# Delta-rule stage: squares of q with a padded selector, block-diagonal states, blank rows stored inside the slots

## The edit

- The squares of q: the selector becomes a row of zeros with two columns of ones in the middle, of which a window of 128 columns is taken as weights; the squares stream past it, and eight matmuls add into one bank as heads by tokens. VectorE copies that (`sums_q`), and at the slot's end one more matmul turns it to tokens by heads (`turn_squares`, a new use "sqt" in the ring).
- The state of two heads stands as two diagonal blocks of a 128 x 128 tile whose rest is zero, in a buffer of its own; `from_state` is 16 matmuls of 128 rows by 128 columns in place of 32 of 64 by 64, and takes its banks one by one. VectorE reads contiguous heads from them.
- In slot 1 two of the four taps of k1 are put ahead of `from_state`.
- SyncE stores the two blank tiles after levels 1 and 4 of the slot and not at once behind the decay rows.

```diff
+        names += ["sqt"]
         return names + ["ks.0", "ks.1", "qs.0", "qs.1"] * t + DVE_D
...
-        pick = sb("pick", [P, 2])
+        pick = sb("pick", [P, 2 * (PAIRS - 1) + P])
+        sums_q = sb("sums_q", [H0, P])
...
-        S = rb[:, :, :].rearrange("p h d -> p (h d)").bitcast(F32).rearrange("p (k d) -> p k d", d=D0)
+        S = sb("S", [P, PAIRS, P])
...
-                    for s in sendings:
+                    for s, level in zip(sendings, (1, 4)):
+                        lone_wait(sp, actb.full.sem, actb.full.at(b, actb.uses.at(t, f"t.{level}.0")), sp_passed)
                         blank_tile(sp, s, bass.ds(b * TPB + t, 1))
...
                 for pr in range(PAIRS):
-                    mm = pe.matmul(bk[:, 2 * pr:2 * pr + 2], sqT[:, pr, :], pick[:, :], start=True, stop=True)
+                    at = 2 * (PAIRS - 1 - pr)
+                    mm = pe.matmul(bk[:, 0:P], pick[:, at:at + P], sqT[:, pr, :], start=(pr == 0), stop=(pr == PAIRS - 1))
                 mm.then_inc(dveb.full.sem, 1)
+            def turn_squares(b, t):
+                dveb.was_done(pe, b, t, "sq") if t >= 0 else pe.wait_ge(dveb.done.sem, dveb.done.at(b, 1))
+                bk = dveb.fill(pe, b, "sqt")
+                pe.matmul(bk[:, 0:H0], sums_q[:, :], c["ident"][0:H0, 0:H0], start=True, stop=True
+                          ).then_inc(dveb.full.sem, 1)
...
-                taps(b, src, "k1", 0, 4)
+                done = 2 if t == 1 else 0
+                taps(b, src, "k1", done, 4 - done)
...
             def from_state(b, t, a, name):
-                if a == 0:
-                    actb.was_done(pe, b, t, "s.1")
-                banks = dveb.fill(pe, b, f"{name}.0", banks=2)
-                for i in range(8):
-                    for half, bk in enumerate(banks):
-                        hh = 2 * i + half
-                        mm = pe.matmul(bk[:, i * D0:(i + 1) * D0], kqT[rows(hh), hh // 2, a, :],
-                                       S[rows(hh), hh // 2, :], start=True, stop=True)
-                        if i == 7:
-                            mm.then_inc(dveb.full.sem, 1)
+                for half in range(2):
+                    if a == 0:
+                        actb.was_done(pe, b, t, f"s.{half}")
+                    bk = dveb.fill(pe, b, f"{name}.{half}")
+                    for i in range(4):
+                        pr = half * 4 + i
+                        mm = pe.matmul(bk[:, i * P:(i + 1) * P], kqT[:, pr, a, :], S[:, pr, :], start=True, stop=True)
+                    mm.then_inc(dveb.full.sem, 1)
...
+                    turn_squares(b, t)
                     if t == 1:
+                        taps(b, hT[t], "k1", 0, 2)
                         from_state(b, t, 0, "ks")
                         from_state(b, t, 1, "qs")
                     decayed(b, t)
...
-                                nc.scalar.activation(S[:, G * 4:G * 4 + 4, :],
-                                                     bk[:, 0:4 * D0].rearrange("p (a n) -> p a n", n=D0), ACT.Copy
-                                                     ).then_inc(actb.done.sem, 1)
+                                for half in range(2):
+                                    at = slice(half * D0, half * D0 + D0)
+                                    ins = nc.scalar.activation(S[at, G * 4:G * 4 + 4, at],
+                                                               bk[at, 0:4 * D0].rearrange("p (a n) -> p a n", n=D0),
+                                                               ACT.Copy)
+                                ins.then_inc(actb.done.sem, 1)
...
-            def squares_of_q(b, f):
+            def squares_of_q(b):
                 bk = dveb.empty(dve, b, "sq")
+                dve.tensor_copy(sums_q[:, :], bk[0:H0, 0:P]).then_inc(dveb.done.sem, 1)
+
+            def squares_by_token(b, f):
+                bk = dveb.empty(dve, b, "sqt")
                 dve.wait_ge(q_kept.sem, q_kept.at(b, f))
                 dve.tensor_copy(ss[:, 0, :], bk[:, 0:H0]).then_inc(dveb.done.sem, 1)
...
                             if (l, G) == (6, 1):
+                                squares_by_token(b, t + 1)
                                 sum_squares_o(b, t)
...
-                            hs = slice(half, None, 2)
+                            hs = slice(half * 8, half * 8 + 8)
                             bk = dveb.empty(dve, b, f"ks.{half}")
```

More of the change, by code:

```diff
@@ L688, in delta_attention @@
         dveb = NamedRing(ctx, nc, "to_dve", bank[6:8],
-                         Uses(["sq"] + DVE_D, [dve_slot(t) for t in range(U)],
+                         Uses(["sq", "sqt"] + DVE_D, [dve_slot(t) for t in range(U)],
                               [f"r{i}.{half}" for i in range(1, 5) for half in range(2)] + ["o.0", "o.1", "out"]))
@@ L993, in _ @@
             query_squares(0, 0)
+            turn_squares(0, -1)
             decayed(0, -1)
@@ L1237, in _ @@
             for zero in (hT[0][:, 0:TAPS - 1], x_all[:, N + 1:N + 3, :], hTz, mr[:, :, N:N + 2],
-                         gates["bias"][:, N, :], gates["dec"][:, turns, :]):
+                         gates["bias"][:, N, :], gates["dec"][:, turns, :], pick[:, :]):
                 pool.memset(zero, 0.0)
             pool.memset(rs[:, :, :, :], 1.0).then_inc(zeroed, 1)
-            for zero in (z2, v2, o):
+            for zero in (z2, v2, o, S):
                 last = pool.memset(zero[:, :, :], 0.0)
@@ L1280, in keep_q @@
             def keep_q(b, t):
-                lone_wait(pool, dveb.done.sem, dveb.done.at(b, dveb.uses.at(t, "sq") if t >= 0 else 1), pool_passed)
+                lone_wait(pool, dveb.done.sem, dveb.done.at(b, dveb.uses.at(t, "sqt") if t >= 0 else 2), pool_passed)
                 pool.tensor_scalar(rs[:, (t + 1) % TPB, 0, :], ss[:, 0, :], 1e-6 * D0, 1e-6 * D0 * 4e-6, ALU.mult, ALU.add
@@ L1433, in correct @@
                 ins.then_inc(dveb.done.sem, 1)
-            for a in range(2):
-                for half in range(2):
-                    dve.memset(pick[half * D0:(half + 1) * D0, a:a + 1], float(a == half))
+            for half in range(2):
+                at = 2 * (PAIRS - 1) + half
+                dve.memset(pick[half * D0:(half + 1) * D0, at:at + 1], 1.0)
             norm_h(0, 0, False)
@@ L1448, in _ @@
             silu_q(0, 0)
-            squares_of_q(0, 0)
+            squares_of_q(0)
+            squares_by_token(0, 0)
             scale_k(0, -1)
@@ L1480, in _ @@
                         if l == 5:
-                            squares_of_q(b, t + 1)
+                            squares_of_q(b)
                             silu(b, "z0", z2)
```

## The computation

```python
q, k, v = silu(conv4(x @ W_in)); z = x @ W_in[:, 3*KV:]
q = l2norm(q) * 64 ** -0.5; k = l2norm(k)
def step(S, inp):                       # over time, per head
    qt, kt, vt, gt, bt = inp
    S = S * exp(gt)
    pred = einsum('bhk,bhkv->bhv', kt, S)
    S = S + einsum('bhk,bhv->bhkv', kt, (vt - pred) * bt)
    return S, einsum('bhk,bhkv->bhv', qt, S)
y = norm_w * rmsnorm(y) * silu(z)
x = x + y @ W_o
```

## The kernel as it stood

| | |
|---|---|
| median of 3 runs | 7055.97 us (7048.7 to 7073.78) |
| profiled execution, its own time | 7079.48 us |
| its span in the profile | 7077.4 us |
| TensorE matmul busy | 6006.2 us (85%) |
| TensorE weight load busy | 4474.9 us (63%) |
| VectorE, ScalarE, GpSimd busy | 52%, 46%, 36% |
| mean granted TensorE clock | 0.917 of full |

### Its profile

How to read it: one execution, slowest core, us unless ns; L and a number is a source line. 1 busy time by engine, 2 the same in 40 slices (tenths; PEclk the granted TensorE clock), 3 DMA queues, 4 the chain that set the end, 5 groups by cost and what they waited for, 6 DMA issues and landing times. The chain is left out here.

```text
span 7077.4 us, 188914 instructions
## 1 busy us (share of the span) xinstructions
PE 6006.2 (85%) x68003; PEld 4474.9 (63%) x68004; DVE 3698.0 (52%) x7183; ACT 3271.5 (46%) x7090; POOL 2513.9 (36%) x2357
## 2 busy tenths in 40 slices
PE   5999999999999999999999999675888678886587
PEld 4666666666666666666666666463666456665486
DVE  5555554555555554554555554654444456665433
ACT  2555554555555554554555554142333244553165
POOL 5445444444444444444444443342000100002554
PEclk9999998999999998999999999897999889997588
DMA  3000000000000000000000000111000000001124
GB/s 97 16 18 20 20 14 20 18 16 20 20 14 20 18 15 20 14 20 20 14 20 20 20 14 14 37 47 42 0 0 0 2 1 0 0 0 31 37 59 120
DMA packets 99093, 159.13 MB, mean 22 GB/s; under 512 B 19972, under 2 KB 82244, under 8 KB 96068
## 3 DMA queue, kind: packets, MB, share of 16 engines
q1 hardware_dynamic: 76260, 121.44, 5.3%
q0 software_dynamic: 14080, 26.64, 1.1%
q10 hardware_dynamic: 8320, 4.19, 0.2%
HBM read 118.03 MB, written 104.87 MB: 31 GB/s over the span
## 5 line engine op out<-in xcount | busy, mean ns | idle before, releaser
L784 PE MATMUL bank<-wc,hT 128*128 128x512 f32 x2088 | 1156.8, 676 | 120.9 <-issue 107.6
L941 PE MATMUL bank<-X,kqe 128*128 128x64 f32 x6240 | 774.2, 277 | 75.2 <-DVE rb L1426 54.6
L941 PEld LDWEIGHTS bank<-X,kqe 128*128 128x128 f32 x6240 | 726.3, 192 | 99.2 <-DVE rb L1426 70.2
L1171 ACT ACTIVATE TT<-bank 128x512 bf16<-128x512 f32 x640 | 382.1, 597 | 731.7 <-PE bank L922 729.3
L784 PEld LDWEIGHTS bank<-wc,hT 128*128 128x128 f32 x2088 | 393.0, 212 | 448.9 <-issue 425.8
L1465 DVE TENSOR_TENSOR yb<-bank,masks 128x512 bf16<-128x512 f32 x768 | 527.3, 687 | 256.4 <-PE bank L904 248.0
L1405 DVE TENSOR_TENSOR kqe<-bank,ex 128x512 f32<-128x512 f32 x520 | 335.1, 686 | 337.7 <-PE bank L850 337.7
L1301 POOL TENSOR_SCALAR_AFFINE_SELECT kqe<-kqe 128x512 f32<-128x512 f32 x260 | 215.0, 827 | 817.2 <-DVE kqe L1405 817.2
L1268 POOL TENSOR_TENSOR qa<-qa,qt 128x512 f32<-128x512 f32 x390 | 486.3, 1268 | 34.8 <-POOL qt L1263 34.8
L1171 ACT ACTIVATE T<-bank 128x512 bf16<-128x512 f32 x640 | 348.9, 595 | 272.6 <-PE bank L915 270.6
L1126 ACT ACTIVATE ex<-bank,gate_bias_all 128x128 f32<-128x128 f32 x1040 | 290.0, 372 | 384.6 <-DVE kqe L1405 183.6
(11 more groups left out here) (526 smaller groups left out, 13338.5 us busy)
## 6 DMA issues: line engine op xcount, KB each, us to landing
sent_l0f<-blank_l0f SPq DMA_DIRECT2D x64, 528.0 KB
sent_l1m<-blank_l1m SPq DMA_DIRECT2D x64, 528.0 KB
xin<-sent_l1m SPq DMA_DIRECT2D x139, 66.0 KB
taken_l1m<-back_l1m SPq DMA_DIRECT2D x16, 512.0 KB, 8.7
xin<-sent_l0f SPq DMA_DIRECT2D x75, 66.0 KB
decay_sums<-decay_rows SPq DMA_DIRECT2D x264, 3.0 KB
cw_stage<-in_L_attn_conv_w_dram SPq DMA_DIRECT2D x4, 1024.0 KB, 6.2
out_dram<-x_sb ACTq DMA_DIRECT2D x8, 512.0 KB, 6.8
```

What stands on the lines that cost most here:

```text
L784: mm = pe.matmul(bk[:, :], src[:, j:j + P], w["wc"][:, j, at * 512:(at + 1) * 512], start=(j == 0), stop=(j == TAPS - 1))
L941: mm = pe.matmul(bk[:, i * D0:(i + 1) * D0], lhsT(hh), rhs(hh), start=True, stop=True)
L1171: nc.scalar.activation(dst, bk[:, :].rearrange("p (h a u) -> p h a u", h=8, u=1 << l), ACT.Copy).then_inc(actb.done.sem, 1)
```

## On the chip

Change in run time: -2.8%.

The changed kernel takes 6859.23 us, median of four runs (6851.76 to 6865.31), against 7058.95 us (7048.7 to 7073.78), now of four runs too: a ratio of 0.9715, 95% interval 0.9695 to 0.9735. The two profiled executions took 7079.48 and 6851.76 us. The last matmul of the delta stage's output projection starts at 4444.8 us before and at 4240.2 us after, so 204.6 us lie in the delta stage; the further 22.8 us between the two spans lie behind it, where the program is the same.

A forecast was written before the change was run, and what follows sets the result against it. TensorE, nearly always busy in the delta stage, pays waits and clock in full: 2.0 + 1.2 + 1.7 - 0.6 = 4.3 us a turn, 138 us over 32 turns, taken as 150 us for deeper falls; 6905 us, between 6815 and 7020.

The forecast's parts named there:

- The squares: Squares of q in the delta stage: 128 streamed columns cost about the same, keep the array active, return most of 2.0 us.
- the second turn of the sums: At each slot's end in the delta stage: costs about 0.3 us of TensorE a slot, 0.6 us a turn.
- The products with the state: Between ks and qs: block diagonals, half-by-half release and early taps remove stop and clock fall, 3.2 us; 1.2 us stays.
- a wait behind the early taps: Before the products of pairs: k1's two remaining taps must cover ScalarE; 2 us of new waiting charged.
- the jump's 3.4 us: Jump to the next turn: moving the blank stores mid-slot halves its cost, saving 1.7 us; the fall behind may stay.
- only two of the three falls in it were counted: In the turn read, clock halves after state products, after the jump and behind the squares; the jump's fall may stay.
- the terms of the forecast that count on clock: Per turn in the delta stage: 2.0 us behind the squares and 1.7 us behind the products with the state.
- The rival outcome: Delta stage: ScalarE wait and extra ring step bring clock falls, 3 us a turn above savings, 7150 us; slower 0.07.

## Review

### Why the prediction was right in direction and too small

The forecast was 6905 us (6815 to 7020), faster with 0.86; measured were 6859.23 us, a gain of 200 us where 150 us had been forecast.

**The main cause.** TensorE's clock falls to its lower level (1.2 GHz) far less often in the delta stage. Counted as (1 - granted clock) over the time from 200 to 4200 us, the "clock lost", the kernel before lost 226.1 us and the changed one loses 10.1 us. In the kernel before some 97 us of it lay behind the products with the state, 73 us behind the squares and 56 us at the jump. Three parts of the change hold the clock up. Put back to the old form one at a time, the squares with two columns cost 89.4 us of clock, the products on 64 rows and 64 columns 86.8 us, and the blank stores at the jump 37.4 us. That these come to 213.6 us, nearly the whole 216.0 us, is in part luck: with the old squares a good third of the 99.5 us lost lay behind the wait for ScalarE and the jump, and not behind the squares.

**The squares: mechanism and size right.** The forecast said that 128 streamed columns cost what two cost and keep the array active, worth 2.0 us a turn, and took 0.6 us off for the second turn of the sums. With the same weight loads and no second turn, the kernel with two columns took 6898.24 us and the one with 128 columns 6820.14 us; their delta stages ended 65.5 us apart, 2.05 us in each of 32 turns, beside 74 us of lost clock. The 16 records took 2.04 us with 128 columns and 1.94 us with two. The second turn was near its price: the kernel that sums by tokens at once, with the same 128 columns, ended its delta stage 10.7 us before the change although it lost 15.2 us more clock, an estimate of 26 us or 0.8 us a turn, which is two records of 0.39 us. Its whole time was 39 us shorter by the medians; of the 27.5 us between the two profiled executions, 16.8 us lie behind the stage, where the two programs are the same.

**The products with the state: the term that was mis-sized most.** The forecast gave 3.2 us a turn (1.5 us of stop, 1.7 us of clock) and charged 2 us for a wait behind the early taps, so 1.2 us. With the old products alone put back the kernel took 6938.23 us, 79 us or 2.5 us a turn. The stop was sized rightly (47.7 us over 32 turns, 1.49 us each) and the wait too (57.3 us, 1.79 us each); the clock was not: 86.8 us, some 2.9 us in each of the 30 turns that the 4000 us hold, where one window of one turn had shown 1.7 us. What the forecast did not separate is which of the two things lowers the clock. With the stop put back but the products whole (128 by 128), no fall began at the stop, and the delta stage grew by 53.1 us: the stop's own 40.7 us and 15.6 us of clock, nearly all lost behind the wait for ScalarE. So it is not the stop alone; the small products had to be there. Whether they lower the clock without a stop, no run shows.

The Trainium skill's page "TensorE: Matmul & The Clock Gate", section "HAM oscillation — how this bites in real kernels", lays such falls to waits between bursts of matmuls. The fall behind the jump with the stores at it agrees (4.25 us of wait, then a granted clock of 0.84 and 0.73). The fall behind the two-column squares does not: TensorE had been busy 3.61 of 4 us, with one wait of 0.39 us, and fell to 0.58.

**The blank stores: right, with a part left out.** The forecast halved the jump's 3.4 us and let the clock behind it stay low. With the stores put back at the jump the kernel took 6933.78 us, 75 us or 2.3 us a turn where 1.7 us had been forecast. The wait alone is worth 49.1 us (108.3 against 59.2 us); most falls behind it, 37.4 us of lost clock, went as well: in the change the clock falls behind three of the jumps.

The Trainium skill's page "Runtime: NRT & Kernel Launch", section "Instruction fetch mechanics", says that a taken branch to what is not yet fetched waits for a DMA transfer. The jump's wait fits that, 2.11 us with 4 GB/s moving and 4.25 us with stores at 198 GB/s; that it is a fetch, no row shows.

**The early taps: a cost.** The charge of 2 us a turn was right in kind. With all four taps behind, the kernel took 6811.62 us, 48 us less than the change: the wait for ScalarE before the products of pairs went, and the clock lost within the turns rose by 5 us only. They are no part of the gain.

**The sum.** Undone singly from the change, squares, products and stores add 39 + 79 + 75 = 193 us to the time, near the 200 us measured, and 54.8 + 78.7 + 74.4 = 207.9 us to the delta stage, near its 204.6 us. The early taps' 48 us are not to be taken off once more: with the old products put back their wait was 5.3 us and not 57.3 us. That the parts add up like this is worked out; no run undid two at once.

**Why the forecast was too small.** The clock was read from single windows of one turn, and only two of the three falls in it were counted. Behind the squares of that turn the clock was low before and after the window of 0.50 too, so that this fall cost 3.4 us and not 2.0 us:

```profile
3120.00:3124.00 4.00, 4.00 (x55) 4.00 (x55) 1.27 (x3) 2.14 (x4) 0.00 (x0) 0.82 0.00 0
...
3128.00:3132.00 4.00, 4.00 (x39) 2.33 (x36) 1.91 (x2) 2.13 (x4) 0.22 (x2) 0.83 0.00 0
```

In the same trace the sum over 4000 us, some 30 turns, was 226 us, 7.5 us a turn; the terms of the forecast that count on clock came to 3.7 us a turn, and the fall at the jump, 1.9 us a turn, was put at nothing. The rival outcome, that the new wait for ScalarE and the extra ring step would bring falls of their own, came only in small: behind that wait of 1.79 us the clock fell in three of 32 turns, 5 us in all.

### What to carry to other kernels

Read the granted clock as a sum over the whole stage before pricing a change in TensorE-bound code, and look at what TensorE did before each fall, which need not be a wait. Where weight loads fill the time of a matmul, as they did behind the two columns, widening the stream to 128 columns, if only with zeros, cost next to nothing here (2.04 against 1.94 us for 16 records) and gave back 65 to 78 us. Keep bulk transfers away from a loop's jump: moving these gave 75 us. Test each companion of a good change by itself, for two of them cost time: the early taps 48 us, the second turn of the sums some 26 us as an estimate. And compare stage by stage where the rest of the program is the same, for that rest differed by up to 22 us between these kernels.

### What the runs showed of the hardware that was not expected

- A busy TensorE lost its clock where a waiting one kept it: stops of 1.27 us between full products brought no fall, and two-column matmuls with only a wait of 0.39 us behind them ended in a window at 0.58.
- The same wait does not always end the same way. The wait of 1.79 us for ScalarE let the clock fall in three turns of 32 in the change and in 13 of 31 with the stop put back; behind the 31 jumps of some 1.9 us it fell three times in the change (two to nine times in the other kernels without the stores there), behind the 31 of some 3.5 us 21 times.
- Thirty-two records of 64 rows by 64 columns and sixteen of 128 by 128 both took about 2.0 us: half the array's rows, at twice the rate of records. A fuller array does the same heads in the same time.
- The jump of TensorE's loop cost 1.9 us in the mean with 4 GB/s moving (59.2 us over 31), and 3.5 us in the mean (108.3 us over 31), 4.5 us at most, with the stores at it.
